# The opening of a one-core kernel: x and constants loaded first, most weights behind the fifth tile, waits only for what is used next

### What is the reference?

```python
proj = hidden_states @ in_proj_w.T                      # 256 -> 2 * 512
hs, gate = proj[..., :I], proj[..., I:]
u = silu(causal_conv4(hs) + conv_b)
x_dbl = u @ x_proj_w.T                                  # 512 -> 64 + 16 + 16
dt, Bm, Cm = rmsnorm of each part
dt = softplus(dt @ dt_proj_w.T + dt_proj_b)
dA, dBu = exp(dt[..., None] * -exp(A_log)), (dt * u)[..., None] * Bm
h = dA_t * h + dBu_t                                    # scan over the 1024 steps, 512 x 16 states
y = (einsum(h, Cm) + u * D) * silu(gate)
x = layernorm(x + y @ out_proj_w.T)
hidden = x @ W1 + b1                                    # 256 -> 1024
imag = w_imag * sin(theta + 0.1 * hidden)
q = hidden + (cos(theta) * w_real + sin(theta) * w_imag) * imag * 0.1
x = layernorm(x + relu(q) @ W2 + b2)
```

### What was edited?

Constants and parameters are loaded first, then x of the first tile, the hs half of `win`, `wx` and `wdt`. The A rows of the two slots go behind x of the third and the fourth tile, and the other weights, the gate half of `win` among them, behind x of the fifth. The loads of the two spread rows `w_row` are gone; a small matmul on TensorE makes them. VectorE's setup is put in another order (the parts of A early; scaling of the feed-forward weights at the second tile's dt), the two sines of the setup stand in front of the first silu, engines wait at first use, and the rounds of reciprocal roots ahead of iteration -3 are left out. The diff, cut to its core:

```diff
+FIRST_ROUND = 3
...
 def rounds(j, k):
 
-    return max(j.static + k + AHEAD + 1, 0)
+    return max(j.static + k + FIRST_ROUND + 1, 0)
...
+        N_EARLY, N_LOADS = 2, 5
+        CONSTANTS, A_ROWS, X_PROJ, DVE_SETUP = 18, 23, 47, 52
...
         def _(sp_):
-            bcol, ccol = POFF["bw"][0], POFF["cw"][0]
-            for dst, src in ((win[:, :, :], w_in), (cst[:, :], consts), (prm[:, :], params), (wx[:, :, :], w_x),
-                             (wdt[:, :], w_dt), (wo[:, :, :], w_out), (wf1[:, :, :], w1), (wf2[:, :, :], w2),
-                             (b2_bc[:, :], b2),
-                             (w_row[:, 0, :], params[0:N, bcol:bcol + 1].rearrange("n o -> o n").to_broadcast([P, N])),
-                             (w_row[:, 1, :], params[0:N, ccol:ccol + 1].rearrange("n o -> o n").to_broadcast([P, N]))):
-                sp_.dma_start(dst, src, allow_slow_non_contiguous=True).then_inc(m_in, 16)
+            for dst, src in ((cst[:, :], consts), (prm[:, :], params)):
+                sp_.dma_start(dst, src).then_inc(m_first, 16)
             for slot in range(2):
                 sp_.sem_inc(m_out[slot], 1)
-            sp_.wait_ge(s_set["dve"], DVE_SETUP)
-            for q in range(3):
-                for slot in range(2):
+
+            def load_weights():
+
+                sp_.dma_start(win[:, :, 0:I], w_in[:, :, 0:I]).then_inc(m_win, 16)
+                for dst, src in ((wx[:, :, :], w_x), (wdt[:, :], w_dt)):
+                    sp_.dma_start(dst, src, allow_slow_non_contiguous=True).then_inc(m_early, 16)
+
+            def load_more_weights():
+                for dst, src in ((win[:, :, I:2 * I], w_in[:, :, I:2 * I]), (wf1[:, :, :], w1), (wf2[:, :, :], w2),
+                                 (wo[:, :, :], w_out), (b2_bc[:, :], b2)):
+                    sp_.dma_start(dst, src, allow_slow_non_contiguous=True).then_inc(m_in, 16)
+
+            def load_a_rows(slot):
+
+                sp_.wait_ge(s_set["dve"], A_ROWS)
+                for q in range(3):
                     sp_.dma_start(rw[32 * q:32 * q + N, slot, :, :],
                                   a_parts[:, q:q + 1, :].to_broadcast([N, TS, I])).then_inc(m_rows0, 16)
...
+                    if j.tile(7) == 0:
+                        load_weights()
+                    if 2 <= j.tile(7) < 4:
+                        load_a_rows(j.slot(7, 2))
+                    if j.tile(7) == 4:
+                        load_more_weights()
                 if j.on(3):
                     sp_.wait_ge(s_r1, j.count(-1))
...
         @block.tensor
         def _(pe):
-            pe.wait_ge(m_in, 16 * N_LOADS)
+            pe.wait_ge(m_first, 32)
             a0 = POFF["A_log"][0]
             for m in range(MI):
                 last = T.transpose(G0[0:N, P * m:P * (m + 1)], prm[:, a0 + N * m:a0 + N * (m + 1)], ident)
             last.then_inc(s_set["pe"], 1)
-            pe.wait_ge(s_set["dve"], DVE_SETUP)
-            pe.wait_ge(m_rows0, 16 * 6)
 
...
+                if t == 0 and j.tile(k) == 0:
+                    pe.wait_ge(m_rows0, 16 * 6)
                 if t == 0:
                     pe.wait_ge(m_rows[j.slot(k, 2)], j.uses(k, 2) * (16 * 3))
                 pe.wait_ge(s_p1, j.count(k - 1, PAIRS, p))
...
+                        if j.tile(0) == 0:
+                            pe.wait_ge(s_set["dve"], DVE_SETUP)
+                            pe.wait_ge(m_in, 16 * N_LOADS)
                         pe.wait_ge(s_x1Te, j.count(-2))
                         T.matmul(G2[:, :], xkT[:, 0, :], win[:, 0, I:2 * I], start=True, stop=False)
...
+                        if j.tile(-2) == 0:
+                            pe.wait_ge(s_set["dve"], DVE_SETUP + 2)
                         up(G1[:, 0:2 * P], wf1, 0, 0, 2, x1T)
...
+                        if j.tile(3) == 0:
+                            pe.wait_ge(s_set["dve"], X_PROJ)
+                            pe.wait_ge(m_early, 16 * N_EARLY)
...
+                        if j.tile(6) == 0:
+                            pe.wait_ge(m_win, 16)
...
+                        if j.tile(6) == 0:
+                            pe.wait_ge(s_set["dve"], CONSTANTS)
+                            T.matmul(Y[:, 0:2 * N], bc[0:N, :], lb[0:N, 0:2 * N], start=True, stop=True).then_inc(s_set["pe"], 1)
...
         @block.scalar
         def _(act):
-            act.wait_ge(m_in, 16 * N_LOADS)
-            act.wait_ge(s_set["dve"], DVE_SETUP - 5)
+            act.wait_ge(m_first, 32)
...
-            S.activation(tt[:, 3, :], tt[:, 1, :], ACT.Sin, scale=SIN_SCALE).then_inc(s_set["act"], 1)
-            S.activation(tt[:, 4, :], tt[:, 2, :], ACT.Sin, scale=SIN_SCALE).then_inc(s_set["act"], 1)
             exp_ln_tables()
-            act.wait_ge(s_set["dve"], DVE_SETUP)
...
-                if j.static + k < -AHEAD:
+                if j.static + k < -FIRST_ROUND:
                     return
...
+                if not (j.on(k) or j.on(k + 3) or j.on(k - 3)):
+                    return
...
+                    if j.tile(k + 3) == 0:
+                        act.wait_ge(s_set["dve"], CONSTANTS)
+                        S.activation(tt[:, 3, :], tt[:, 1, :], ACT.Sin, scale=SIN_SCALE).then_inc(s_set["act"], 1)
+                        S.activation(tt[:, 4, :], tt[:, 2, :], ACT.Sin, scale=SIN_SCALE).then_inc(s_set["act"], 1)
                     for m in range(MI):
...
         @block.vector
         def _(dve):
-            dve.wait_ge(m_in, 16 * N_LOADS)
+            dve.wait_ge(m_first, 32)
...
-            setup(V.scalar_tensor_tensor(zb[:, :], prow("b1"), TURNS, turn0[:, :], MUL, ADD))
-            setup(V.tensor_scalar(turn0[:, :], turn0[:, :], -1.0, None, MUL))
-            setup(V.tensor_scalar(wf1[:, :, :], wf1[:, :, :], TURNS, None, MUL))
-            setup(V.tensor_scalar(wf2[:, :, :], wf2[:, :, :], 1.0 / TURNS, None, MUL))
             setup(V.memset(one[:, :], 1.0))
             setup(V.memset(tiny[:, :], TINY))
-
+            setup(V.memset(cb[:, :], 0.0))
+            setup(V.memset(bc[0:N, :], 1.0))
+            setup(V.tensor_scalar(lb[0:N, 0:N], ident[0:N, 0:N], prow("bw", N), None, MUL))
+            setup(V.tensor_scalar(lb[0:N, N:2 * N], ident[0:N, 0:N], prow("cw", N), None, MUL))
+            assert done[0] == CONSTANTS, done[0]
+            dve.wait_ge(s_set["pe"], 1)
+            setup(V.tensor_copy(a_parts[:, 0, :], G0[0:N, :]))
+            setup(V.tensor_tensor(rest[0:N, 0, :], G0[0:N, :], a_parts[:, 0, :], SUB))
+            setup(V.tensor_copy(a_parts[:, 1, :], rest[0:N, 0, :]))
+            setup(V.tensor_tensor(rest[0:N, 0, :], rest[0:N, 0, :], a_parts[:, 1, :], SUB))
+            setup(V.tensor_copy(a_parts[:, 2, :], rest[0:N, 0, :]))
+            assert done[0] == A_ROWS, done[0]
...
-            for q, dst in enumerate((maskB, maskC)):
-                setup(V.scalar_tensor_tensor(v3(dst[:, :]), v3(mask), N ** 0.5, spread(w_row[:, q, :]), MUL, MUL))
+            setup(V.memset(selX[ROWS:P, :], 0.0))
+            setup(V.memset(selE[ROWS:P, :], 0.0))
+            setup(V.tensor_reduce(steps[:, :], unperm.rearrange("p (t b) -> p t b", b=B), AX.X, ADD))
             for m in range(MI):
...
-
+            setup(V.scalar_tensor_tensor(zb[:, :], prow("b1"), TURNS, turn0[:, :], MUL, ADD))
+            setup(V.tensor_scalar(turn0[:, :], turn0[:, :], -1.0, None, MUL))
+            setup(V.memset(dtT[R:R + 1, :], 1.0))
+            setup(V.memset(cz[:, :, :, :], 0.0))
+            setup(V.memset(X[1][:, :], 0.0))
+            dve.wait_ge(s_set["pe"], 2)
+            for q, dst in enumerate((maskB, maskC)):
+                setup(V.scalar_tensor_tensor(v3(dst[:, :]), v3(mask), N ** 0.5, spread(Y[:, N * q:N * (q + 1)]), MUL, MUL))
+            dve.wait_ge(m_early, 16 * N_EARLY)
             setup(V.tensor_scalar(wx[:, :, 0:R], wx[:, :, 0:R], RMS_GAIN * R ** -0.5, None, MUL))
             setup(V.tensor_scalar(wx[:, :, R:XW], wx[:, :, R:XW], RMS_GAIN * N ** -0.5, None, MUL))
             setup(V.tensor_scalar(wdt[0:R, :], wdt[0:R, :], prow("dtw", R), R ** 0.5, MUL, MUL))
-            setup(V.memset(dtT[R:R + 1, :], 1.0))
-            setup(V.memset(cz[:, :, :, :], 0.0))
-            setup(V.memset(X[1][:, :], 0.0))
-            dve.wait_ge(s_set["pe"], 1)
-            setup(V.tensor_reduce(steps[:, :], unperm.rearrange("p (t b) -> p t b", b=B), AX.X, ADD))
-            setup(V.tensor_copy(a_parts[:, 0, :], G0[0:N, :]))
-            setup(V.tensor_tensor(rest[0:N, 0, :], G0[0:N, :], a_parts[:, 0, :], SUB))
-            setup(V.tensor_copy(a_parts[:, 1, :], rest[0:N, 0, :]))
-            setup(V.tensor_tensor(rest[0:N, 0, :], rest[0:N, 0, :], a_parts[:, 1, :], SUB))
-            setup(V.tensor_copy(a_parts[:, 2, :], rest[0:N, 0, :]))
-            setup(V.memset(cb[:, :], 0.0))
-            setup(V.memset(selX[ROWS:P, :], 0.0))
-            setup(V.memset(selE[ROWS:P, :], 0.0))
+            assert done[0] == X_PROJ, done[0]
...
+                    if j.tile(2) == 1:
+                        dve.wait_ge(m_in, 16 * N_LOADS)
```

(15 more changed lines are left out.)

### What does the profiler show before the change?

How to read it: one execution, slowest core, us unless ns; L and a number is a source line. 1 busy time by engine, 2 the same in 40 slices (tenths; PEclk the granted TensorE clock), 3 DMA queues, 4 the chain that set the end, 5 groups by cost and what they waited for, 6 DMA issues and landing times.

```text
span 2063.5 us, 40327 instructions
## 1 busy us (share of the span) xinstructions
PE 1922.7 (93%) x11396; PEld 1229.6 (60%) x11396; DVE 1866.2 (90%) x4479; ACT 1816.9 (88%) x2705; POOL 1742.2 (84%) x2566
## 2 busy tenths in 40 slices
PE   0478999999999999999999999999999999999995
PEld 0434566666666666666666666666666666665554
DVE  3159999999999999999999999999999999999991
ACT  1478899999999999999999999999999999999863
POOL 0564899999999999999999999999999999998645
PEclk9779999999999999999999999999999999999997
DMA  4143323332343233323332333233323332333300
GB/s 109 30 87 54 70 59 60 78 73 62 60 78 73 62 60 77 74 61 60 77 74 61 60 77 74 61 61 77 74 61 61 77 75 64 57 71 72 67 7 13
DMA packets 96300, 134.51 MB, mean 65 GB/s; under 512 B 16781, under 2 KB 92301, under 8 KB 92622
## 3 DMA queue, kind: packets, MB, share of 16 engines
q1 hardware_dynamic: 96078, 131.93, 33.0%
HBM read 71.59 MB, written 58.72 MB: 63 GB/s over the span
## 4 chain that ended last, share of the span: by engine, by line
PE 68%; DVE 16%; issue 8%; ACT 2%; POOL 1%; DMA 1%; DVEq 0%; SPq 0%; ACTq 0%; POOLq 0%
PE G L359 13%; PE X L342 9%; PE Y L351 9%; PE G L367 9%; PE E L335 8%; DVE X L774 7%; DVE ah L769 6%; PE G L373 4%; PE G L461 3%; PE G L425 2%; PE G L420 2%; PE G L427 2%; PE Y L447 2%; PE Y L388 2%; PE G L441 1%
## 5 line engine op out<-in xcount | busy, mean ns | idle before, releaser
L774 DVE SCALAR_TENSOR_TENSOR X<-X,bs,ah 128x256 f32<-128x256 f32 (+1 forms) x1536 | 834.1, 573 | 37.1 <-PE X L342 21.6
L769 DVE TENSOR_TENSOR ah<-X,dA 128x256 f32<-128x256 f32 (+1 forms) x1536 | 731.2, 503 | 20.7 <-ACT dA L543 3.3
L537 ACT ACTIVATE dA<-E 128x1024 f32<-128x1024 f32 x512 | 522.5, 1020 | 63.0 <-PE E L335 50.6
L543 ACT ACTIVATE dA<-dA 128x1024 f32<-128x1024 f32 x512 | 527.1, 1055 | 0.0
L342 PE MATMUL X<-rw,selX 96*128 96x512 bf16 x1024 | 392.9, 384 | 22.5 <-DVE ah L769 20.4
L995 POOL TENSOR_SCALAR cv<-hs,prm 128x128 f32<-128x128 f32 x1024 | 365.2, 379 | 32.2 <-ACT hs L679 31.1
L335 PE MATMUL E<-rw,selE 96*128 96x512 bf16 x1024 | 308.4, 382 | 5.5 <-DMA rw<-row_store 3.2
L342 PEld LDWEIGHTS X<-rw,selX 96*128 96x128 bf16 x1024 | 99.3, 97 | 301.9 <-DVE ah L769 158.5
L367 PE MATMUL G<-wf,kf 128*128 128x256 f32 x1024 | 262.9, 391 | 16.4 <-ACT kf L652 16.4
L351 PE MATMUL Y<-ah,cz 128*32 128x512 f32 x2048 | 273.3, 606 | 0.6 <-DVE v L825 0.4
L924 POOL TENSOR_SCALAR kf<-kf,amp,turn 128x128 f32<-128x128 f32 x512 | 222.1, 451 | 51.1 <-ACT kf L579 50.7
(11 more groups left out here) (144 smaller groups left out, 3304.0 us busy)
## 6 DMA issues: line engine op xcount, KB each, us to landing
row_store<-parts SPq DMA_DIRECT2D x384, 128.0 KB, 2.4
rw<-row_store SPq DMA_DIRECT2D x192, 256.0 KB, 6.5
xn<-in_x SPq DMA_DIRECT2D x256, 32.0 KB
xk<-in_x SPq DMA_DIRECT2D x256, 32.0 KB
out<-ot SPq DMA_DIRECT2D x256, 32.0 KB
wf<-in_w SPq DMA_DIRECT2D x2, 1024.0 KB
rw<-a_parts SPq DMA_DIRECT2D x6, 256.0 KB, 9.6
win<-in_w_in SPq DMA_DIRECT2D x1, 1024.0 KB
```

The costliest lines, as they stand in the source:

```text
L537: S.activation(pair(j, k, t), E[:, :], ACT.Exp).then_inc(s_p1, 1)
L543: S.activation(pair(j, k, t), pair(j, k, t), ACT.Exp, scale=-1.0).then_inc(s_da, 1)
L769: V.tensor_tensor(ah[:, t % ASTEPS, c], X[(t - 1) % 2][:, c], dA[:, step_slot(j, 0, t), c], MUL).then_inc(s_ah, n)
L774: V.scalar_tensor_tensor(X[t % 2][:, c], X[t % 2][:, c], bs[:, j.slot(0, RING), t:t + 1], ah[:, t % ASTEPS, c], MUL, ADD).then_inc(s_h, n)
```

### How fast was the old version?

| | before |
|---|---|
| measured, median of 3 (lowest to highest) | 2060.73 us (2059.64 to 2064.22) |
| the profiled execution, its own time | 2065.24 us |
| its span | 2063.5 us |
| TensorE (PE) busy | 1922.7 us, 93% |
| VectorE (DVE) busy | 1866.2 us, 90% |
| ScalarE (ACT) busy | 1816.9 us, 88% |
| GpSimd (POOL) busy | 1742.2 us, 84% |
| DMA, mean over the span | 65 GB/s |
| row stores (`row_store<-parts`), issue to landing | 2.4 us median |
| mean granted clock of TensorE, share of full speed | 0.979 |

### What happened to the run time?

Run time went down by 2.2%.

The changed kernel took 2015.17 us (median of 4 runs, 2012.67 to 2017.07) against 2060.62 us for the kernel before on the same chip: 45.4 us less, ratio 0.9776 with a 95% interval of 0.9759 to 0.9793.

What follows compares the result with a forecast made beforehand. With TensorE busy for 93% of the span, the prediction looked to the serial opening rather than the tiles. Gain 51 - 2.5 - 1 = 47.5 us, so 2060.7 - 47.5 = 2013.2; predicted 2013 us, range 2005 to 2023.

Steps and rivals of the forecast that it cites:

- The three waits: Opening: loads, VectorE's setup and A rows precede x; without them the first transposition comes near 7.5 us, 51 us earlier.
- The fifth tile's x held up by the A rows: Pipeline filling: this x lands near 35 us, wanted at 32.7, so 2.5 us of delay reach the chain.
- The sines ahead of the first silu: ScalarE, before the first silu: two setup sines cost 0.4 us, or 1.7 with a table load; taken as 1 us.
- The scaling of the feed-forward weights: VectorE during the filling: 2.5 us of work that falls where VectorE waits, so nothing is subtracted.
- The later tiles move along: After the opening: the filling keeps its chain and all 64 tiles, about 30 us each, move with the earlier start.
- the rival of a worse phase for good: Later tiles: 0.8 us more on each of 60 gives the gain back, about 2062 us; same 0.01, slower 0.02.

### Why was the prediction right?

The main cause of the measured 45.4 us is that the first tile's x, and with it the filling of the pipeline, no longer waits for loads, setup and A rows that it does not need. In the profiles TensorE first transposes x at 6.67 us instead of 58.84, and the first exponents of the scan, which end the filling, come 48.1 us earlier. From there to the end of the span the kernel before, the changed one and the four kernels between them take 1941.4 to 1946.9 us: the end comes earlier by what the first exponents do, within 5.5 us.

- **The three waits, worth 51 us in the forecast.** The forecast put the first transposition of x near 7.5 us, once loads, setup and A rows no longer stand ahead of it; it came at 6.67, 52.17 earlier than before. Undone one at a time in the changed kernel, and read at the first exponents: with the A rows (the copies of the parts of A into `rw`) ahead of x again they came 24.4 us later (2040.24 us, 20.7 us of the gain lost by the ratios); with all weights and the slow spread rows ahead of x 12.6 us later (2026.99 us, 8 us by the ratios); with ScalarE's early rounds of reciprocal roots back (and the sines back in the setup), which tie the first tiles to the end of VectorE's setup, 8.4 us later (2021.90 us, 3.7 us by the ratios). That is 45.4 together of the 48.1 at the first exponents, but by the ratios of the times 32.4 of 46.3; the three were never undone together, and each ratio is uncertain by 3 to 4 us. So the A rows are clear in the time, the weights just clear, and the early rounds clear in the trace alone. The other way round, moving the A rows alone in the kernel before gave 20.7 us by the ratio (2044.37 us). These four times were taken on a chip where the kernel before took 2065.55 us.
- **The fifth tile's x held up by the A rows, 2.5 us in the forecast.** The forecast let this x land near 35 us and TensorE want it at 32.7. This step failed on its second number. Each slot's rows, with the four loads of x behind them, did hold the queue for about 11 us (issues at 11.95 and 22.86), and x of the fifth tile landed near 35.6 us, an estimate from the end of its issue at 33.65 and the 2 us that the first and the fourth tile's x took from there. But the chain was itself later than assumed: TensorE came to it at 36.31 and did not wait. It did wait 3.39 us for x of the fourth tile, up to 24.73, and that cost nothing, because the next step, the first silu, needs the first tile's convolution, which GpSimd ended at 29.00. The margin was small: with all weights ahead of x, TensorE waited 1.04 us for the fifth tile's x. The whole filling took 61.8 us with the rows inside it and 61.6 us with the rows ahead of x.
- **The sines ahead of the first silu, 1 us in the forecast.** Mis-sized: 1.66 us from the end of the convolution sum to the silu, most of it a second table load of 1.28; without the sines there it was 0.04. The forecast had 0.4 without and 1.7 with a table load and took 1 between them; the second held. The Trainium skill, "ScalarE: Activation LUTs", section "What ACT_TABLE_LOAD costs", states about 1283 ns for the load, which agrees, and 1380 ns of draining on top; the 1.66 us has no room for that here.
- **The scaling of the feed-forward weights, nothing in the forecast.** Right: VectorE did it from 63.56 to 66.13 us, had nothing else to do until 70.91, and the first exponents did not wait for it.
- **What I did not see.** The projection weights come behind x, so the first projection gains 1.4 us less than the transposition (50.79 against 52.17); with the weights ahead of x it followed the copy of x within 0.1 us. The small matmul that replaces the spread rows stands in front of the second tile's transposition. The second projection ran at half rate, 3.77 us for its 16 matmuls where it took 2.05 in the kernel before. From the first projection to the third tile's transposition that makes 2.2 us (50.79 to 48.55). Behind the silu 1.4 us came back, 1.0 of it in a faster fourth projection (2.68 against 3.67 us, at a granted clock of 0.74 against 0.50). The sum, 52.17 less 4.1, is close to the forecast gain of 47.5 because what was missed about equals the 2.5 us that did not occur. That the small terms add up is luck; the large one, 51 us, was right for the reason given.
- **The later tiles move along.** Right: the forecast had all 64 tiles follow the start. From the third tile's `x1b`, the sum with the feed-forward bias, to the end the two profiles take 1810.1 and 1813.0 us, and the rival of a worse phase for good, 0.8 us on each of 60 tiles or 48 us, did not come about.
- **45.4 us measured, 52.6 between the two spans.** The profiled execution of the kernel before was slower than its median (2065.24 against 2060.62 us), that of the changed kernel its fastest (2012.67). Between the first exponents and the third `x1b` the six traces of this study scatter from 129.4 to 136.9 us, in step with the granted clock there (0.97 for the shortest, 0.91 for the two longest). That these stretches make the scatter is read from the windows and was not tried by itself.

### What carries over to other kernels?

Where a pipeline is busy for 93% of its span, look for the stretch in which it isn't, and ask of each wait there what the first tile needs of it: here three serial waits were all removable, and put back one at a time they cost 8 to 24 us at the first exponents. On a shared queue the order of issue is a priority list: first what the first tile reads, then what must only be there by its own first use, and slow spread copies replaced or last. Check that moved loads really land before their use while the pipeline fills; the event table (same event, both kernels) shows in a few rows what was given back and where.

### What did the runs show of the hardware that was not expected?

The granted clock did not tell the rate of the first matmuls. The first projection of 16 matmuls took 3.78 us in the kernel before and 3.75 in the changed one, the second 2.05 and 3.77, all in stretches that are listed at a granted clock of 1.00 (the column behind the five engines; DMA share and GB/s follow); here the second projection of the changed kernel and, from the kernel before, the first two:

```profile
14.50:18.50 4.00, 3.93 (x18) 3.75 (x18) 3.15 (x6) 0.14 (x2) 0.00 (x0) 1.00 0.83 86
```

```profile
60.00:64.00 4.00, 4.00 (x18) 3.77 (x18) 0.16 (x1) 1.87 (x4) 0.00 (x0) 1.00 0.15 49
64.50:67.00 2.50, 2.19 (x18) 2.03 (x18) 0.16 (x1) 2.05 (x5) 0.00 (x0) 1.00 0.10 30
```

18 matmuls fill about 4 us in the first two and 2.2 in the third. In the kernel before TensorE had idled for 40 us ahead of the slow one. The Trainium skill, "TensorE: Matmul & The Clock Gate", section "Part 1: The HAM clock gate (the "warmup" mystery)", says that the lower of two clock levels is the state of an idle engine; the duration of that first projection agrees, the listed clock does not. The changed kernel's second projection was slow though TensorE had worked from 9.18 us on with one pause of 0.46; its third, at 19.29, took 2.05. No run isolates this.

Loads issued behind copies of A rows also took longer to issue: four loads of x took 2.86 us with only the two loads of constants and parameters ahead of them, and 6.35 us behind six copies of A rows.
